# Delta-rule rounds on Trainium2: value transposes ahead of the key transposes, projections between the row swaps, half of the value scaling on ScalarE, and the levels' filler work in halves

**Trace summary.** One profiled execution on the slowest core, in us unless ns is written; L12 is line 12 of the kernel. 1 busy time (PEld: TensorE's weight loads), 2 busy tenths in 40 slices (PEclk: granted clock), 3 DMA queues, 4 the chain that ended last, 5 costly groups with the idle time before them and its releaser, 6 DMA issues. The chain is left out here.

```text
span 781.8 us, 16516 instructions; the slowest of 8 cores (762.8 to 781.8 us)
## 1 busy us (share of the span) xinstructions
PE 684.9 (88%) x6856; PEld 528.2 (68%) x6856; DVE 443.6 (57%) x893; ACT 324.4 (41%) x735; POOL 177.6 (23%) x163
## 2 busy tenths in 40 slices
PE   3978899888988898999977789999999897768998
PEld 2856787677777786788965445555556886545765
DVE  1796797777877798433542366666664226362111
ACT  2934643355315641232221366666664213452221
POOL 1040028000730056000340033333332001231211
PEclk9979999999999999766898699999999998669999
DMA  6240210202020304122007700000000496000800
GB/s 211 96 125 2 70 42 16 97 8 105 1 110 3 98 9 141 47 68 79 2 0 220 251 1 1 1 1 1 1 2 1 111 334 226 1 1 3 299 1 7
DMA packets 13113, 54.58 MB, mean 70 GB/s; under 512 B 2608, under 2 KB 6320, under 8 KB 8944
## 3 DMA queue, kind: packets, MB, share of 16 engines
q1 hardware_dynamic: 12608, 53.19, 20.6%
q10 hardware_dynamic: 432, 0.34, 0.2%
HBM read 53.35 MB, written 0.13 MB: 68 GB/s over the span
## 5 line engine op out<-in xcount | busy, mean ns | idle before, releaser
L1726 POOL TENSOR_SCALAR room<-room 128x1601 f32<-128x1601 f32 x32 | 51.3, 1604 | 134.8 <-DVE room L1715 134.8
L1694 DVE TENSOR_REDUCE room<-bank 128x1 f32<-128x800 f32 x64 | 60.6, 987 | 12.2 <-PE bank L1553 11.8
L1179 POOL TENSOR_TENSOR dn_R<-dn_vp,dn_ks 128x512 f32<-128x512 f32 x8 | 10.0, 1271 | 246.8 <-DVE dn_ks L1337 246.8
L766 PE MATMUL bank<-xnT,pool 128*128 128x256 f32 x256 | 64.4, 407 | 1.8 <-DVE dn_AT L1254 1.8
L1553 PE MATMUL bank<-room 64*128 64x400 f32 (+1 forms) x256 | 56.8, 550 | 3.9 <-ACT room L1647 2.8
L766 PEld LDWEIGHTS bank<-xnT,pool 128*128 128x128 f32 x256 | 50.6, 204 | 11.0 <-issue 3.0
L1647 ACT ACTIVATE room<-bank,room 128x800 f32<-128x800 f32 x32 | 29.8, 931 | 55.2 <-DVE room L1697 55.2
L1021 ACT ACTIVATE pool<-bank 128x512 f32<-128x512 f32 x32 | 18.6, 593 | 81.2 <-PE bank L766 67.3
L1568 PE MATMUL bank<-ident,room 128*128 128x128 f32 x384 | 48.7, 277 | 0.4 <-DVE pool L1705 0.4
L1581 PE MATMUL bank<-pool,room 128*64 128x256 f32 (+1 forms) x364 | 45.5, 386 | 2.4 <-ACT room L1662 2.4
L1568 PEld LDWEIGHTS bank<-ident,room 128*128 128x128 f32 x384 | 45.8, 148 | 0.7 <-DVE pool L1705 0.6
(11 more groups left out here) (302 smaller groups left out, 1462.2 us busy)
## 6 DMA issues: line engine op xcount, KB each, us to landing
pool<-in_m_w SPq DMA_DIRECT2D x12, 1152.0 KB, 10.2
pool<-in_dn_w SPq DMA_DIRECT2D x3, 2048.0 KB, 8.1
pool<-in_mla_tall SPq DMA_DIRECT2D x8, 704.0 KB, 5.3
room<-in_m_w SPq DMA_DIRECT2D x4, 1152.0 KB, 31.9
pool<-in_dn_wz SPq DMA_DIRECT2D x4, 1024.0 KB, 7.7
dn_wo<-in_dn_wo SPq DMA_DIRECT2D x4, 1024.0 KB, 4.9
pool<-in_dn_w SPq DMA_DIRECT2D x2, 1024.0 KB, 13.5
pool<-in_mla_low SPq DMA_DIRECT2D x8, 192.0 KB, 3.4
```

Source lines behind the costliest of these rows:

```text
L766: last = nc.tensor.matmul(m.bank[:, bank, SEQ * a:SEQ * a + SEQ], w[:, k, 2 * hf + a, HW * ch:HW * ch + HW], m.xnT[:, k, :], start=(k == 0 ...
L1694: nc.vector.tensor_reduce(nh[:, u % 2, half:half + 1], m.bank[:, 2 * half:2 * half + 2, 0:width], mybir.AxisListType.XY, ALU.max, negate=T ...
L1726: nc.gpsimd.tensor_scalar(prob[:, u % 2, :], prob[:, u % 2, :], rec[:, u % 2:u % 2 + 1], 1.0, ALU.mult, ALU.mult).then_inc(s_pn, 1)
```

**Starting point.**

- median of 3 runs: 784.54 us (783.94 to 791.33)
- profiled execution: 783.95 us, span of the slowest core 781.8 us
- spans of the 8 cores: 762.8 to 781.8 us
- mean granted TensorE clock, by core: 0.919 to 0.944
- TensorE matmul busy: 684.9 us, 88%
- VectorE busy: 443.6 us, 57%
- ScalarE busy: 324.4 us, 41%
- GpSimd busy: 177.6 us, 23%

**Task.**

```python
qkvz = hidden @ W_qkvz                    # q, k, v, z of 16 key heads; 2 value heads each
mixed = silu(conv4(q, k, v))              # causal convolution, 4 taps
q, k = l2norm(q), l2norm(k)
beta, g = sigmoid(b), -exp(A_log) * softplus(a + dt_bias)
G = cumsum(g, -1)
M = where(strict_lower, beta * exp(diff) * (k k^T), 0)
A = where(lower, scale * exp(diff) * (q k^T), 0)
Tinv = solve_triangular(I + M, I, lower=True)
u0, w = Tinv @ (beta * v), Tinv @ (beta * exp(G) * k)
# scan over the chunks: u = u0 - w S; o = A u + qd S; S = exp(gC) S + kd^T u
x = x + (rms_norm(o * silu(z)) * norm_weight) @ W_out
```

**Modification.** In `front`, the four value transposes come before the key transposes, and the row swaps alternate with the first two of the four projections; the other two follow. ScalarE scales the first two value groups out of PSUM, in four instructions each, and VectorE the other two. VectorE also takes the second row swap after the key scaling. In each of levels 1 to 5 the filler is split: half of it goes ahead of the x products, half behind, and its bank and the pad move to a place before "x" in `RING`. Of the four decay rows, two are made behind the first output products and two behind the second pair of output transposes. In the last round the folded products move in the same way.

```diff
-    FRONT = [("kk", c) for c in range(C)] + [("qk", c) for c in range(C)] + [("k",)]
+    FRONT = [("kk", c) for c in range(C)] + [("qk", c) for c in range(C)]
+    V_ACT = 2
...
-    FRONT += [("v", g) for g in range(4)] + [("n", c) for c in range(C)] + PJ[:2] + [("pad", 0)] + PJ[2:4]
+    FRONT += [("v", g) for g in range(4)] + [("k",), PJ[0], ("n", 0), PJ[1], ("n", 1), PJ[2], PJ[3], ("pad", 0)]
...
-        LEVEL_JOBS += two("t1", l) + two("x", l) + [FILL[l], ("pad", l)] + two("y", l)
+        LEVEL_JOBS += two("t1", l) + [FILL[l], ("pad", l)] + two("x", l) + two("y", l)
...
-    FOLD_B = dict(enumerate([PJ[3]] + [("pad", l) for l in range(1, TOP)] + [("z", 2), ("sr",), ("z", 3)], 1))
+    FOLD_B = dict(enumerate([PJ[1]] + [("pad", l) for l in range(1, TOP)] + [("z", 2), ("sr",), ("z", 3)], 1))
...
-    V += [("x0", c) for c in range(C)] + [("kd", h) for h in range(GR)] + [("v", g) for g in range(4)]
+    V += [("x0", 0)] + [("kd", h) for h in range(GR)] + [("x0", 1)] + [("v", g) for g in range(V_ACT, 4)]
...
+        if n == "v" and job[1] < V_ACT:
+            return am, job
...
-                def project(e, jobs):
+                def project(e, jobs, parts=range(2)):
...
-                        bank = take(job, e, e - 1)
+                        bank = take(job, e, e - 1) if 0 in parts else bank_of(job)
...
-                    for c in range(C):
+                    bank = take(("k",), e, e)
+                    for j in range(J):
+                        last = nc.tensor.transpose(m.bank[:, bank, P * j:P * j + P], k[:, j, 0:P], m.ident[:, 0, :])
+                    last.then_inc(pm.sem, 1)
+
+                    def swapped(c):
                         bank = take(("n", c), e, e)
                         pe.wait_ge(vm.sem, vm.after(e, ("w0", c)))
                         nc.tensor.matmul(m.bank[:, bank, 0:2 * PR * 32], swap[:], w0[:, c].rearrange("p m n -> p (m n)"),
                                          start=True, stop=True).then_inc(pm.sem, 1)
+                    for c in range(C):
+                        if not last_round(e):
+                            project(e + 1, PJ[c:c + 1])
+                        else:
+                            folded(c)
+                        swapped(c)
                     if not last_round(e):
-                        project(e + 1, PJ[:4])
-                    else:
-                        folded(0)
-                        folded(1)
+                        project(e + 1, PJ[2:4])
...
+                        ahead(FILL[l], [0])
+                        if last_round(e):
+                            fold.first_products(pe, l + 1, job(FOLD_A[l + 1]))
                         for c in range(C):
                             pe.wait_ge(vm.sem, vm.after(e, ("t1", l, c)))
                             pe.wait_ge(am.sem, am.after(e, ("y", l - 1, c)))
                             x_products(l, c)
-                        ahead(FILL[l])
+                        ahead(FILL[l], [1])
                         if last_round(e):
-                            folded(l + 1)
+                            fold.second_products(pe, l + 1, job(FOLD_B[l + 1]))
...
+                        elif not last_round(e):
+                            for g in range(2, 4):
+                                decay_rows(e + 1, g)
...
-                        if not last_round(e):
-                            if c == 0:
-                                for g in range(4):
-                                    decay_rows(e + 1, g)
+                        if c == 0 and not last_round(e):
+                            for g in range(2):
+                                decay_rows(e + 1, g)
...
+                def values(e):
+                    act.wait_ge(ph.sem, ph.after(e, "nk"))
+                    for g, (h, c) in list(enumerate(GS))[:V_ACT]:
+                        act.wait_ge(pm.sem, pm.after(e, ("v", g)))
+                        for j in range(J):
+                            last = nc.scalar.activation(vp[:, h, C * j + c, :], m.bank[:, bank_of(("v", g)), P * j:P * j + P],
+                                                        ACT.Copy, scale=nk[:, C * j + c:C * j + c + 1])
+                        last.then_inc(am.sem, 1)
...
+                    swapped(0)
                     src = bank(("k",))
                     for h in range(GR):
                         t.tensor_tensor(kd[:, h], src, E[:, 2 * h, :, P - 1:P].to_broadcast([P, 4, P]),
                                         ALU.mult).then_inc(vm.sem, 1)
-                    for g, (h, c) in enumerate(GS):
+                    swapped(1)
+                    for g, (h, c) in list(enumerate(GS))[V_ACT:]:
```

More of the change, by code:

```diff
@@ L484, in delta_rounds @@
     V += [(n, 1, h) for h in range(GR) for n in ("r2", "ms")] + [("x+", q) for q in range(4)]
-    A = [("y", l, c) for l in range(TOP) for c in range(C)]
+    A = [("v", g) for g in range(V_ACT)] + [("y", l, c) for l in range(TOP) for c in range(C)]
     A.insert(A.index(("y", 4, 0)), "zs")
@@ L692, in take, with gate_job @@
                     return n % 8
-                def gate_job(e, s, job):
+                def gate_job(e, s, job, parts=range(C)):
                     if first(e):
@@ L701, in gate_job @@
                     pe.wait_ge(s_wz, e * 16 + 16)
-                    bank = take(job, e, e - 1)
-                    for c in range(C):
+                    bank = take(job, e, e - 1) if 0 in parts else bank_of(job)
+                    for c in parts:
                         for k in range(KD):
@@ L707, in gate_job @@
                                                     start=(k == 0), stop=(k == KD - 1))
-                    last.then_inc(pj.sem, 1)
+                    if C - 1 in parts:
+                        last.then_inc(pj.sem, 1)
                 def gates_ahead(e, s):
@@ L763, in project @@
                         _, ch, hf = job
-                        for a in range(2):
+                        for a in parts:
                             for k in range(KD):
@@ L768, in project @@
                                                         start=(k == 0), stop=(k == KD - 1))
-                        last.then_inc(pj.sem, 1)
+                        if 1 in parts:
+                            last.then_inc(pj.sem, 1)
                 def front(e, s):
@@ L787, in front @@
                         last.then_inc(pm.sem, 1)
[L788 to L791, removed]
                     for g, (h, c) in enumerate(GS):
@@ L822, in job, with ahead @@
                         return take(name, e, e)
-                    def ahead(name):
+                    def ahead(name, parts=range(2)):
                         if last_round(e):
@@ L827, in ahead @@
                         if name[0] == "p":
-                            project(e + 1, [name])
+                            project(e + 1, [name], parts)
                         else:
-                            gate_job(e + 1, 1 - s, name)
+                            gate_job(e + 1, 1 - s, name, parts)
                     def two_banks(name):
@@ L1132, in rest @@
                         silu(e + 1, 1 - s, 3)
-                rounds(act, lambda e, s: None, project, rest, gates_ahead)
+                rounds(act, lambda e, s: values(e), project, rest, gates_ahead)
                 for t in range(C):
```

**Predicted.** TensorE was taken to bound the kernel, with only its idle time to be won. Gains of 4.8 + 0.9 + 0.9 + 3 less 2.5 gave 7.1 us, so 777.5 us, range 771 to 784.5.

**After the run.** The kernel now needs 2.7% more time.

The change made the kernel slower: 806.16 us median (804.28 to 810.44) beside 787.93 us for the kernel before on the same chip, a ratio of 1.027 with a 95% interval of 1.022 to 1.032. The forecast was 777.5 us.

What follows compares the result with a forecast made beforehand.

Steps and rivals of the forecast that it cites:

- The front: Rounds 0 to 2: first projection fills the row-swap gap, 1.6 us won each, 4.8 us; last round's second folded job, 3 us.
- The decay rows: Splitting the making of the decay rows may give 0.3 us a round, 0.9 us in all.
- the levels count as nothing: Levels: half filler covers 0.37 us mask wait, 0.45 us transpose idle returns; counted nothing, save 0.3 us a round in level 2.
- the last round's levels: Second chunk's transposes wait for VectorE's copies of the folded result: 0.5 us net lost in five levels, 2.5 us.
- The strongest way to slower: ScalarE, busy with taps and gates, copies the filler later: 20 levels lose 0.6 us each, about 789 us; slower chance 0.09.

**Why the prediction was wrong.**

**Main cause of the outcome.** One line that moves the filler's and the pad's place in the PSUM ring ahead of the x products costs about 37 us. (PSUM is the memory that TensorE writes its products to; a ring place fixes the bank of a job.) With the change complete but that line as before, the kernel took 769.31 us instead of 806.16 us (ratios to the kernel before 0.980 and 1.027). With the new line and the fillers left whole it took 815.04 us, against 779.13 us with the levels wholly as before (1.041 and 0.986). Of the first difference 18.8 us lie in the levels of the last round, 11.7 us in the levels of rounds 0 and 1 and 1.1 us in those of round 2; most of the rest, 3.2 us, lies in the tails. Eight places behind the filler now stands the first bank of the second chunk's transposes, and eight behind the pad, which holds the second folded product in the last round, their second bank. So these transposes wait for ScalarE's copy of the filler (0.40 us idle per level in rounds 0 to 2, where the profile names no releaser but the wait goes with the line) and in the last round for VectorE's copy of the folded product (0.52 or 0.74 us per level).

**The front: right.** The forecast let the first projection run in the gap ahead of the second row swap and won 1.6 us in each of three fronts and, with less waiting for VectorE, 3 us in the last round. On cores 4 to 7 the stretch from k k^T to the first transposes went from 18.1, 17.6, 17.1 and 16.4 us to 17.0, 15.1, 15.1 and 13.4 us. TensorE's idle time fell by 1.3 us in each of the first three and by 2.2 us in the last; what rounds 1 and 2 won beyond that came with a higher clock (0.93 and 0.95 before, 1.00 after), which the forecast did not count: luck. The remaining 0.59 us wait for VectorE's masking of q k^T was as said. One wait was not in the forecast: the new place of the first folded product costs 1.4 to 1.6 us ahead of level 1 in the last round. The decay rows, put at 0.3 us a round, gave about 0.2 us: a tail at full clock went from 31.4 to 31.2 us. With everything but the levels changed, the ratio was 0.986 (0.976 to 0.996), about 11 us won, where the forecast had 8.7 us for these parts.

**The step that failed first: "the levels count as nothing".** I had seen the bank wait and set its 0.45 us (measured 0.40 us) against the 0.37 us gap that the half filler covers. In steady levels that balance nearly held: a level without a stall went from 5.35 to about 5.5 us, since two halves of a filler take 2.12 us from start to start and a whole one 1.92 us, and the levels of round 2 went from 34.4 to 35.7 us. But in rounds 0 and 1 the levels went from 34.9 and 35.2 to 38.6 and 40.5 us, because TensorE stood still for 3 to 5 us in level 5 on every core, in the middle of a run of products, while the 2 MB weight load was in flight, and then ran at half the clock. Before, there were shorter such stalls, of 1.0 to 2.0 us; I had them as "issue" in the timeline and did not ask what they were. With the weight load moved to the tail of the round these stalls were gone, both levels fell to 33.9 and 34.8 us, and the kernel took 795.94 us instead of 806.16. That the wait is TensorE's own program coming behind the load rests on the instruction packets: on core 0 they come every 4 to 7 us in this stage, and in the stalled stretch none came for 10 us. On all 8 cores the late packet came 4.9 to 6.5 us after the load's issue, and TensorE went on 2.2 to 2.5 us behind it. Why the ring's line moves the stall is argued only: it delays TensorE against the start of the load by some tenths of a microsecond. In the kernel with the old line an instruction packet came 0.9 us after the load's issue on core 0, in the changed one none for 6 us. The halves are not needed for it: with whole fillers and the new line the stalls were 3.4 to 5.6 us.

**The largest miss: the last round's levels.** Forecast: 0.5 us net lost in each of five levels, 2.5 us. Measured: 53.7 to 69.6 us, 15.9 us. The forecast's own mechanism was right: five waits of 0.52 or 0.74 us for VectorE's copy. TensorE's idle time explains 3.5 us of the loss (1.4 to 4.9). In the other 12.4 us TensorE is busy with the same products, which take longer at a lower clock: the granted clock of the stretch fell from 0.73 to 0.54 of 2.4 GHz, that is, from a mixture of the two levels to almost only the lower, 1.2 GHz. A group of 64 products took 1.98 us there against 1.16 us at the full clock. My sum priced every wait at its own length and the clock at nothing, although the last round's levels before already ran at 0.73. With the old line these levels took 50.8 us at 0.81, less than in the kernel before, so it is the bank line that takes the clock away and not the halves or the denser front; with the load of the weights moved they stayed at 69.9 us, so the loss there does not come down from the stalls of the earlier rounds. That the gaps themselves pull the clock down fits what was measured but is not isolated: with the old line there was 3.1 us of idle time at 0.81, before there was 1.4 us at 0.73. So the sum of the gaps does not decide it; whether their place does, or what the engine does between them, no run here separates.

The Trainium skill, page "TensorE: Matmul & The Clock Gate", Part 1, describes two clock levels, the upper one for an engine that has been busy. The two levels agree with the products here. The busy time of the profile did not tell the level in this stretch: TensorE's products filled 63.23 of 68.40 us on core 0 and its clock was 0.57.

**The strongest way to slower** named a late copy of the filler by a busy ScalarE, 0.6 us net in each of 20 levels, 789 us. The bank was the right one, but ScalarE was not late: in a level of the third round its copy started 0.16 us after the first transposes, as before (0.17 us). What made the kernel slower came with the waits (the clock, the stall behind the weight load) and cost several times the waits themselves. The chance of 0.09 given to slower by over 1% was far too small for a change whose one certain new dependency stood in all twenty levels.

**What to carry to other kernels.**

When buffers are dealt out by position in a list, moving a job in the list is a change of dependencies as well as of order: for each moved job, look up who takes its buffer next and how long before that its reader ends, and try the new execution order with the old buffer places first. Where TensorE's clock is a mixture of its two levels, a new wait of half a microsecond in every step of a loop can cost several times its length (here 15.9 us in five levels with one such wait each), so such a stretch needs its own term with a wide range. A wait for "issue" in the middle of a run of equal products deserves a look at the instruction packets and the loads around it before anything is reordered there.

**What the runs showed of the hardware.**

- The same products in the same order on TensorE had a granted clock of 0.54 or 0.81 over 50 to 70 us, decided by which PSUM banks two jobs per level used; TensorE's products filled over 90% of both stretches. What in the gaps decides the level is left open.
- A weight load of 2 MB (10.3 us to land) in a stage of short products went with an instruction packet 4.9 to 6.5 us after its issue and a stall of TensorE of 3 to 5 us; where a packet had come by 2.8 us after the issue, the stall was 2.15 us at most. The same load some 16 to 21 us later, beside longer products, cost nothing that the profile shows.
